# Eight bias vectors stored element by element, in place of two TensorE products and a store of rows

### Which function is being tuned?

```python
h = relu(layernorm(x))                     # x: [16, 512, 128], two batches per core
x0 = h
h = h @ fc_in_w.T + fc_in_b
alph = sigmoid(alpha_train)[:, None]
w_eff = w * clip(d, 0, 1) @ w.T
for _ in range(8):                         # dt = 1/8
    ax = adj @ h                           # adj: [512, 512]
    f = alph * 0.5 * (ax - h) + h @ w_eff - h + x0
    h = h + dt * f
out = x + h
```

### What was edited?

VectorE multiplies the bias with all eight powers of R, not four; GpSimd scales the eight sums by the binomials; SyncE stores the eight columns of 128 partitions straight to memory with the DMA's target turned, one element of 4 bytes at a time. TensorE's two products for them and ScalarE's copy are gone, and with them the wait of the first S product for that copy. Four of the terms of C that VectorE added ahead of the second product FR now come behind the first low part of Z, together with the three that stood there.

```diff
--- before.py
+++ after.py
@@ -40,7 +40,7 @@
 WARM_UP = 25
 FILL_R = (5, 5, 1)
 
-FR_READ = (11, 21)
+FR_READ = (11, 17)
 C_COMPLETE = 24
 ODD = (5, 3, 1)
 E_MOST = 1e20
@@ -116,8 +116,8 @@
         R = sb("R", [P, STEPS + 1, P])
 
         C = sb("C", [P, 2, GIANT, P])
-        b_products, b_powers, b_scaled = sb("b_products", [P, GIANT, P]), sb("b_powers", [P, GIANT]), sb("b_scaled", [P, 2, GIANT])
-        binomials, b_rowsT = sb("binomials", [P, 2, GIANT]), sb("b_rowsT", [GIANT, 2, P])
+        b_products, b_powers, b_scaled = sb("b_products", [P, STEPS, P]), sb("b_powers", [P, STEPS]), sb("b_scaled", [P, 2, GIANT])
+        binomials = sb("binomials", [P, 2, GIANT])
         G = sb("G", [P, GIANT, 2, P])
         B = sb("B", [P, T, GIANT * P])
 
@@ -145,7 +145,6 @@
         ps_fr = [ps_tp[0], ps_tp[1]]
         ps_x0T = [ps_st[0], ps_st[1]]
         ps_q = ps_step[1]
-        ps_b = ps_tp[0]
         ps_z = [ps_st[0], ps_acc[0]]
 
 
@@ -167,8 +166,8 @@
         odd_chain, odd_set, odd_added, eps_set = sem("odd_chain"), sem("odd_set"), sem("odd_added"), sem("eps_set")
         C_chain, C_hi_set, C_lo_set = (sem(n) for n in ("C_chain", "C_hi_set", "C_lo_set"))
         binomials_set, b_powers_set, b_scaled_set = (sem(n) for n in ("binomials_set", "b_powers_set", "b_scaled_set"))
-        b_rowsT_done, b_rowsT_set, b_kept_set, G_set, G_ungated_set, B_set, b_ungated_set = (
-            sem(n) for n in ("b_rowsT_done", "b_rowsT_set", "b_kept_set", "G_set", "G_ungated_set", "B_set", "b_ungated_set"))
+        b_kept_set, G_set, G_ungated_set, B_set, b_ungated_set = (
+            sem(n) for n in ("b_kept_set", "G_set", "G_ungated_set", "B_set", "b_ungated_set"))
 
         spread_set, minus_mean_set, rstd_set = sem("spread_set"), sem("minus_mean_set"), sem("rstd_set")
         ln_chain, std_set, centered_set, normed1_set, x0_hi_set, x0_lo_set = (
@@ -200,8 +199,9 @@
             sp.dma_start(N_sb[:, T - 2, P:], adj_rows[T - 1]).then_inc(adj_in[T - 1], 16)
             sp.dma_start(b_rows[:], fc_b.partition_broadcast(P)).then_inc(b_in, 16)
             sp.dma_start(fcT, fc_wT).then_inc(fcT_in, 16)
-            sp.wait_ge(b_rowsT_set, 1)
-            sp.dma_start(b_kept.rearrange("h i d -> i h d"), b_rowsT[:]).then_inc(b_kept_set, 16)
+            sp.wait_ge(b_scaled_set, 1)
+            with nc.allow_non_contiguous_dma(reason="a column of 128 factors per power"):
+                sp.dma_start(b_kept.rearrange("h i d -> d h i"), b_scaled[:]).then_inc(b_kept_set, 16)
             sp.wait_ge(b_kept_set, 16)
             sp.dma_start(G[:], b_kept.rearrange("h i d -> (h i d)").partition_broadcast(P)
                          .rearrange("p (j o d) -> p j o d", o=2, j=GIANT)).then_inc(G_set, 16)
@@ -264,9 +264,9 @@
                                         ALU.mult).then_inc(b_ungated_set, 1)
 
             pool.wait_ge(binomials_set, 1)
-            pool.wait_ge(b_powers_set, GIANT)
-            nc.gpsimd.tensor_tensor(b_scaled[:], b_powers[:].rearrange("p (o i) -> p o i", o=1).to_broadcast([P, 2, GIANT]),
-                                    binomials[:], ALU.mult).then_inc(b_scaled_set, 1)
+            pool.wait_ge(b_powers_set, STEPS)
+            nc.gpsimd.tensor_tensor(b_scaled[:], b_powers[:].rearrange("p (h i) -> p h i", i=GIANT), binomials[:],
+                                    ALU.mult).then_inc(b_scaled_set, 1)
 
             pool.wait_ge(R_set, 4)
             for k in ODD:
@@ -344,11 +344,6 @@
 
                 act.wait_ge(S_set, T * s + t + 1)
                 nc.scalar.activation(S_hi[(s + 1) % 2][:, t], S[:, t], ACT.Copy).then_inc(S_hi_set, 1)
-
-            def b_rows_whole():
-
-                act.wait_ge(b_rowsT_done, 1)
-                nc.scalar.activation(b_rowsT[:], ps_b[0:GIANT, 0:2 * P], ACT.Copy).then_inc(b_rowsT_set, 1)
 
             column_to_rows()
             act.wait_ge(R_done, 3)
@@ -377,7 +372,6 @@
             ins.then_inc(normed1_set, 1)
             x0_high(0)
             x0T_whole(0)
-            b_rows_whole()
             x0T_whole(1)
             x0_high(1)
             l2_high(0)
@@ -488,19 +482,9 @@
                 pe.wait_ge(fcT_in, 16)
                 pe.wait_ge(x0T_set, b + 1)
                 pe.wait_ge(C_chain, FR_READ[b])
-                if b == 0:
-                    pe.wait_ge(b_rowsT_set, 1)
                 for t in range(T):
                     ins = nc.tensor.matmul(ps_tp[b][:, t * D:(t + 1) * D], x0T[:, b, t * P:(t + 1) * P], fcT, start=True, stop=True)
                 ins.then_inc(S4_done, 1)
-
-            def b_power_rows():
-
-                pe.wait_ge(b_scaled_set, 1)
-                pe.wait_ge(C_chain, FR_READ[0])
-                nc.tensor.matmul(ps_b[0:GIANT, 0:P], b_scaled[:, 0, :], ident[:], start=True, stop=True)
-                nc.tensor.matmul(ps_b[0:GIANT, P:2 * P], b_scaled[:, 1, :], R[:, GIANT, :], start=True,
-                                 stop=True).then_inc(b_rowsT_done, 1)
 
             def q_of_x0(n):
 
@@ -580,7 +564,6 @@
                 l2_last(m)
             transpose_x0(0)
             fr(1)
-            b_power_rows()
             transpose_x0(1)
             first_s(0)
             first_s(1)
@@ -726,7 +709,7 @@
             def b_times_r(lo, hi):
 
                 dve.wait_ge(b_in, 16)
-                dve.wait_ge(R_set, 3)
+                dve.wait_ge(R_set, 4)
                 for j in range(lo, hi + 1):
                     nc.vector.scalar_tensor_tensor(b_products[:, j - 1, :], R[:, j, :], 1.0, b_rows[:], ALU.mult,
                                                    ALU.mult, accum_out=b_powers[:, j - 1:j]).then_inc(b_powers_set, 1)
@@ -797,8 +780,8 @@
             dve.wait_ge(minus_mean_set, 1)
             dve.wait_ge(rstd_set, 1)
             normalize(0)
-            b_times_r(1, GIANT)
-            add_c(in_turn(r_terms(0, 3, 4), r_terms(2, 3, 4), r_terms(4, 3)) + r_terms(0, 5))
+            b_times_r(1, STEPS)
+            add_c(r_terms(0, 3) + r_terms(2, 3))
             add_fr(1)
             x0_low(0)
             first_s(0)
@@ -811,7 +794,7 @@
             l2_low(2)
             l2_low(3)
             z_low(0)
-            add_c(r_terms(2, 5) + r_terms(0, 6, 7))
+            add_c(in_turn(r_terms(0, 4, 5, 6, 7), r_terms(2, 4, 5), r_terms(4, 3)))
             assert added[0] == C_COMPLETE
             x0T_low(0)
             dve.wait_ge(C_hi_set, 1)
```

### What did one profiled run look like?

The page is one execution under the profiler, slowest core; times in us unless marked ns, Lnnn a source line. Parts: engine busy times, 40 slices in busy tenths (PEclk is TensorE's granted clock), DMA queues, the critical chain, the costliest instruction groups (busy, mean ns, idle before and its releaser), DMA issues.

```text
span 66.4 us, 1141 instructions; the slowest of 8 cores (65.6 to 66.4 us)
## 1 busy us (share of the span) xinstructions
PE 62.8 (95%) x392; PEld 54.5 (82%) x392; DVE 47.3 (71%) x130; ACT 29.3 (44%) x62; POOL 23.5 (35%) x60
## 2 busy tenths in 40 slices
PE   5999999999999999999999999999999999999930
PEld 5977568888884898889998888888999999999920
DVE  0176799999897779999599549977755922860650
ACT  5583898077663789949860002202012600630000
POOL 4460182690018888879500004637240000000000
PEclk9999999999999999999999999999999999999999
DMA  0869999400000007500000000000000000000052
GB/s 0 151 97 268 304 312 339 112 0 0 0 5 5 2 10 131 185 0 5 0 10 0 0 0 0 0 0 0 0 0 0 0 0 10 0 0 0 31 203 83
DMA packets 2754, 3.75 MB, mean 57 GB/s; under 512 B 308, under 2 KB 1852, under 8 KB 2748
## 3 DMA queue, kind: packets, MB, share of 16 engines
q1 hardware_dynamic: 2748, 3.68, 20.5%
HBM read 3.15 MB, written 0.53 MB: 55 GB/s over the span
## 4 chain that ended last, share of the span: by engine, by line
PE 94%; DVE 1%; issue 0%
PE ps_acc L414 10%; PE ps_acc L415 10%; PE ps_acc L416 10%; PE ps_tp L414 6%; PE ps_tp L415 6%; PE ps_tp L416 6%; PE ps_acc L450 5%; PE ps_acc L420 5%; PE ps_st L415 4%; PE ps_st L416 4%; PE ps_st L414 4%; PE ps_acc L455 4%; PE ps_acc L458 4%; PE ps_tp L425 4%; PE ps_tp L494 3%; PE ps_tp L434 3%
## 5 line engine op out<-in xcount | busy, mean ns | idle before, releaser
L346 ACT ACTIVATE S_hi<-S 128x256 fp32r<-128x256 f32 x12 | 5.0, 418 | 19.6 <-DVE S L698 19.6
L415 PE MATMUL ps_acc<-S_lo,L2T_hi 128*128 128x256 f32 x32 | 9.0, 281 | 0.0
L416 PE MATMUL ps_acc<-S_hi,L2T_lo 128*128 128x256 f32 x32 | 9.0, 281 | 0.0
L414 PE MATMUL ps_acc<-S_hi,L2T_hi 128*128 128x256 f32 x32 | 9.0, 281 | 0.0
L605 DVE TENSOR_TENSOR S_lo<-S,S_hi 128x256 fp32r<-128x256 f32 (+1 forms) x14 | 6.7, 476 | 0.5 <-ACT S_hi L346 0.5
L416 PEld LDWEIGHTS ps_acc<-S_hi,L2T_lo 128*128 128x128 f32 x32 | 6.1, 191 | 0.0
L414 PEld LDWEIGHTS ps_acc<-S_hi,L2T_hi 128*128 128x128 f32 x32 | 6.0, 189 | 0.1
L415 PEld LDWEIGHTS ps_acc<-S_lo,L2T_hi 128*128 128x128 f32 x32 | 6.0, 188 | 0.0
L283 POOL TENSOR_SCALAR gated_q<-q,gate 128x256 f32<-128x256 f32 x4 | 1.9, 478 | 11.2 <-DVE q L688 11.2
L246 POOL TENSOR_TENSOR odd<-odd,odd_term 128x128 f32<-128x128 f32 x9 | 5.0, 557 | 0.7
L420 PE MATMUL ps_acc<-const-bfloat16-1.0 128*128 128x128 bf16 x36 | 4.3, 300 | 0.8 <-PEq L875 0.8
(11 more groups left out here) (157 smaller groups left out, 177.0 us busy)
## 6 DMA issues: line engine op xcount, KB each, us to landing
NT_sb<-adjT_rows SPq DMA_DIRECT2D x3, 256.0 KB, 5.6
N_sb<-adj_rows SPq DMA_DIRECT2D x3, 192.0 KB, 5.8
xs<-x_rows SPq DMA_DIRECT2D x2, 256.0 KB, 6.3
G<-b_kept SPq DMA_DIRECT2D x1, 512.0 KB, 4.7
out<-y SPq DMA_DIRECT2D x4, 128.0 KB, 1.9
N_sb<-adj_column SPq DMA_DIRECT2D x1, 256.0 KB, 4.3
N_sb<-adj_row SPq DMA_DIRECT2D x1, 192.0 KB, 4.3
cols<-columns SPq DMA_DIRECT2D x1, 67.0 KB, 2.2
```

The costliest lines, as they stand in the source:

```text
L346: nc.scalar.activation(S_hi[(s + 1) % 2][:, t], S[:, t], ACT.Copy).then_inc(S_hi_set, 1)
L414: nc.tensor.matmul(o, a[0], b[0], start=start, stop=False)
L415: nc.tensor.matmul(o, a[0], b[1], start=False, stop=False)
L416: return nc.tensor.matmul(o, a[1], b[0], start=False, stop=stop)
```

### How fast was the old version?

| | before |
|---|---|
| time, median of 3 runs | 68.2 us (68.19 to 68.51) |
| the profiled execution: its own time, its span | 68.15 us, 66.4 us |
| spans of the eight cores | 65.6 to 66.4 us |
| TensorE busy | 62.8 us, 95% of the span |
| TensorE's share of the chain of waits | 94% |
| VectorE, ScalarE, GpSimd busy | 47.3, 29.3, 23.5 us |
| granted TensorE clock | 1.00 in all slices of the span |
| VectorE's four bias products | start at 18.52 us, the next group at 19.37 |
| ScalarE's normalized tile of the second batch | done at 18.8 us |
| the broadcast G, 512 KB | landed 4.7 us after its issue |

### Did it help?

The edit cost 19.4% of the run time.

The kernel takes 82.1 us (median of 6, 80.79 to 83.85) where the kernel before takes 68.19 us (median of 6, 67.84 to 68.51): 1.194 times as long, 95% interval 1.187 to 1.202. The ratio leaves out four of the six executions after, in which one half of the chip's cores ran longer than the other. The profiled execution, the fastest of the six, took 80.79 us with spans of 77.3 to 79.0 us; before it was 68.15 us with 65.6 to 66.4 us.

The account below looks back on a forecast made before the run. The prediction took TensorE to bound the kernel, with 94% of the chain of waits. Its sum was 68.2 - 0.53 = 67.7 us for the two matmuls taken out, all else costing nothing; range 67.4 to 68.8 us.

Parts of the forecast that it names:

- two matmuls: In TensorE's program, from 21.25 to the next transposes at 21.78: taking them out moves the transposes up by all 0.53 us.
- slack: At ScalarE's take-up of G: back from TensorE's need at 34.9, G may land as late as about 32.2 without loss.
- estimate of the store: SyncE's store of 1,024 single elements from about 20.8: 3 to 6 us, no row pricing it, G landing at 28.5 to 31.5.
- The way to the other side: Element store takes 8.5 us, G lands at 34, TensorE waits 1.8 us, kernel about 69.4 us; chance of slower 0.17.
- G's way from issue to landing: The broadcast of G behind the store: G lands 4.7 us after its issue.
- VectorE's four extra bias products: Ahead of the second FR product: 0.85 us, against four C terms moved away at 0.26 each; nothing is lost.
- The seven C terms: Moved terms behind the first Z tile: about 1 us more, C split there over a microsecond before its read at 35.49.
- GpSimd's sum of the odd terms: GpSimd's odd chain starts some 0.85 us later and ends near 33.2, for a use at 37.6.

### Why was the prediction wrong?

**The main cause.** The eight bias vectors were stored as 1,024 single elements of 4 bytes, neighbours in memory, and the store took 12.1 to 17.3 us until its semaphore came, where the store of rows took 1.3 us. TensorE then waited for what is built from the bias rows, and ran at half its clock behind the wait. With the same number of elements, but each 64 bytes from the next, the store took 3.3 to 4.5 us and the kernel 66.86 us (68.3 us before), with TensorE waiting for none of it; the broadcast behind it read another tensor there, so only its time counts. With the vectors stored in 128 runs of 32 bytes it took 1.4 to 2.0 us. With neighbours at 4 bytes and the rows 8 KB apart, which differs from the spaced store only in the step inside a row, it took 55.7 to 62.7 us and the kernel 125.2 us.

**Where it failed.** The prediction took 0.53 us off for two matmuls and held that the store would take 3 to 6 us, within a slack that would let G, the bias rows in all partitions, land as late as 32.2. That estimate of the store was the failing step: it took 12.1 to 17.3 us, and G landed at 40.8 to 43.2. The estimate had no row behind it, only the number of elements, and the number isn't what costs: the DMA engines were done with all 1,024 by about 23.1 us at the latest, under 2 us after the issue, and the next issue, which waits for the semaphore, came at 33.2 to 38.8 us. Half of the elements took 7.9 to 18.3 us. The Trainium skill, "DMA: Bandwidth & Descriptors", in "Specifications", says that below 512 bytes the DMA engine does a read-modify-write. By that alone the elements 64 bytes apart would be as slow as neighbours. The measurement, 4 us against 60 us at equal row distance, shows that small size is not enough and neighbours are needed.

**The way to the other side was the right one, but too small.** The prediction's rival said that G would come late, ScalarE would hold back the high part of C (the matrices of TensorE's next products) behind it, and TensorE would wait. It was priced at about 69.4 us by a store of 8.5 us, a landing at 34.0 and a wait of 1.8 us (67.7 and 1.8 make 69.5). That is the path the trace shows: G at 42.9, ScalarE's C part at 44.25, VectorE's at 44.80, TensorE at 45.55. The changed kernel on one core alone came close to this rival: the store took 8.5 us, G landed at 34.2, TensorE waited 2.6 us at a clock of 1.00, and the execution took 69.16 us. On eight cores two things lay above the rival's size. The store took up to twice the 8.5 us, and G's way from issue to landing, taken at 4.7 us, took 4.1 to 8.8 us, mostly longer on the cores that asked earlier. And the rest that TensorE had was not priced as a clock: granted 0.50 from about 37 us to 50.6 us, twelve products took 5.37 us in place of 2.79 us. So 10.06 us of delay and 2.58 us in these products make 12.64 us, which is the difference of the spans (79.0 and 66.4 us). Not all of the 2.58 us is the clock: on the lone core, at a clock of 1.00, the first product behind the wait took 0.50 us in place of 0.23 us, so by estimate some 2.3 us are the clock.

**The gain was there, and larger than forecast.** Removing the two matmuls was to give 0.53 us. With the store made harmless by spacing, TensorE needed 3.59 us from the first transposes to the first Z product, where it had needed 4.41 us: 0.82 us less. The store in 128 runs of 32 bytes gave the same 3.59 us. 0.53 us are the matmuls, 0.15 us shorter transposes behind them (0.59 and 0.44 us), and 0.13 us the products of the first state (1.99 and 1.86 us). With the spacing the kernel gained about 1.4 us in its one execution, of which these 0.8 us are accounted for; the rest wasn't traced.

**What held.** VectorE's four extra bias products cost nothing: it waited 0.53 us for TensorE's product behind them, where it had waited 0.34 us. The seven C terms took 2.15 us and were done at 31.2, and GpSimd's sum of the odd terms ended at 33.6, forecast near 33.2; neither stood on the path.

**What stays open.** The runs show that this store of neighbouring single elements is slow, that the distance of the rows matters as well, and that the cores disturb each other: 8.5 us on one core alone, 12.1 to 17.3 us on eight. They don't show what in the memory does this (a read and write back of a shared stretch, a bank or a channel taken in turn), nor how wide the stretch is. The order of the elements, in which the neighbours of a row come from different partitions, was the same in every run that stored single elements, so neighbours written one behind the other weren't tried. Nor was a kernel that only moves ScalarE's use of G behind the parts of C. One core of the run with half of the elements suggests that it would not get everything back: G had landed there by 32.4, but TensorE paused for 3.9 us with no releaser in the profile, and the span was 71.6 us.

### What carries over to other kernels?

A store's cost is not its number of pieces times a price: look at where the pieces land. Single elements that are neighbours in memory came to 12 to 17 us for 4 KB here, and the DMA engines' busy share showed nothing of it; keep the turning on an engine, or store the runs that the tile has, if the reader's stride isn't the dearer side (it cost 0.9 us of TensorE's time here). And before a small transfer is put ahead of a chain that TensorE needs, price its lateness twice: once as waiting, once as the lower clock that can come behind it: there was none behind a wait of 2.6 us here, and a clock of 0.50 behind the rest from 34.2 to 45.55 us.

### What did the runs show that was not expected?

- With half of the vectors stored, one core's broadcast, which read a tensor that no DMA of the kernel writes, took 11.8 us instead of about 4 us, while other cores' stores were under way. But a core that asked 2.1 us earlier had its rows in at most 3.8 us, so it isn't shown that the stores hold up reads.
- TensorE paused for 3.25 us at 34.2 us, in the middle of a node step whose inputs were long there, with no releaser in the profile (two of the step's last three matmuls followed at 37.47 and 38.43). Such pauses are seen on six cores of the kernel after (up to 3.25 us), on seven with half of the vectors (up to 2.9 us) and on all eight with the rows 8 KB apart (up to 15.9 us). There are none in the kernel before, on the lone core, or where the store took 7.8 us or less. So they come with the slow stores of several cores. In the kernel after they didn't set the end, as G came later still; on one core with half of the vectors TensorE waited for nothing else, and they and the lower clock behind them made the span 71.6 us. Their cause wasn't tested.
- The same 1,024 elements cost between about 4 and 60 us by their addresses alone, and the busy share of the DMA engines fell to zero by about 23.1 us in the kernel after, 10 us or more before the semaphore.
